# TensorE's jump over a skipped code block, written as explicit blocks with a branch prefetch hint ahead of it

## The diff under test

`If`/`Else` on PE is replaced by three named blocks per instance, `plain`, `flagged` and `joined`, and a conditional branch between the first two. Both copies now end in a branch to `joined`. In the plain copy a place is marked 12 slots before its end, and the branch at the end carries a prefetch hint with that place. The slots themselves, their order and all other engines are as they were.

```diff
+HINT_AHEAD = 12
...
                 any_flag = pe.value_load(flags_of(k)[:, H + hg:H + hg + 1])
-                with pe.If(any_flag == 0):
+                plain, flagged, joined = (f"heads{n}_{what}" for what in ("plain", "flagged", "joined"))
+                end = (n + 1) * NG - AHEAD
+                pe.br_cond(any_flag == 0, plain, flagged)
+                with nc.body(plain, valid_engines=[mybir.EngineType.PE]):
                     pe.sem_inc(s_mx["scores"], NMP * HG)
                     pe.sem_inc(s_mx["turned"], HG)
-                    slots(n * NG - AHEAD, (n + 1) * NG - AHEAD, False)
-                with pe.Else():
+                    slots(n * NG - AHEAD, end - HINT_AHEAD, False)
+                    over_flagged = pe.mark_branch_hint_location()
+                    slots(end - HINT_AHEAD, end, False)
+                    pe.br(joined).branch_hint(over_flagged)
+                with nc.body(flagged, valid_engines=[mybir.EngineType.PE]):
                     maxima(n)
-                    slots(n * NG - AHEAD, (n + 1) * NG - AHEAD, True)
+                    slots(n * NG - AHEAD, end, True)
+                    pe.br(joined)
+                nc.switch_bb(joined)
```

## The computation

```python
x = x + attn_a(layernorm(x))     # 16 heads of 16 channels, causal softmax over 2048 tokens
x = x + ffn(layernorm(x))        # sigmoid(xr @ Wr) * (relu(xk @ Wk)**2 @ Wv), token-shifted inputs
x = x + attn_b(layernorm(x))     # softmax(k k^T) over normalised, scaled keys
x = x + ffn(layernorm(x))
```

## The kernel as it stood

| what | value |
|---|---|
| median of 3 runs | 3419.71 us |
| span of the profiled execution | 3426.7 us |
| PE matmul busy | 2995.8 us (87%) |
| ScalarE (ACT) busy | 2226.8 us (65%) |
| VectorE (DVE) busy | 1443.0 us (42%) |
| GpSimd (POOL) busy | 831.3 us (24%) |
| chain that ended last | PE 72%, DVE 13%, issue 9%, ACT 3% |

### Its profile

How to read it: one execution, slowest core, us unless ns; L and a number is a source line. 1 busy time by engine, 2 the same in 40 slices (tenths; PEclk the granted TensorE clock), 3 DMA queues, 4 the chain that set the end, 5 groups by cost and what they waited for, 6 DMA issues and landing times.

```text
span 3426.7 us, 99594 instructions
## 1 busy us (share of the span) xinstructions
PE 2995.8 (87%) x42980; PEld 1325.4 (39%) x42980; DVE 1443.0 (42%) x3534; ACT 2226.8 (65%) x2487; POOL 831.3 (24%) x1278
## 2 busy tenths in 40 slices
PE   7799988988998699986998888998898887998887
PEld 3333333333433244443443444343333333433343
DVE  5322235455454552334333323445445545422344
ACT  2578866676776377673776666776666664777552
POOL 4111122332322122221222121323233221311111
PEclk9899999999999799997999999999999998999988
DMA  5222212221221123222221222221222211222111
GB/s 139 80 74 72 78 42 69 67 71 57 73 62 49 50 59 95 61 63 63 83 72 57 76 74 81 61 60 50 68 67 70 72 54 33 67 64 77 43 41 49
DMA packets 229870, 226.13 MB, mean 66 GB/s; under 512 B 33221, under 2 KB 212933, under 8 KB 229320
## 3 DMA queue, kind: packets, MB, share of 16 engines
q1 hardware_dynamic: 228504, 217.47, 22.2%
q10 hardware_dynamic: 816, 0.79, 0.1%
HBM read 146.80 MB, written 71.32 MB: 64 GB/s over the span
## 4 chain that ended last, share of the span: by engine, by line
PE 72%; DVE 13%; issue 9%; ACT 3%; SPq 1%; DMA 1%; POOL 0%; DVEq 0%; ACTq 0%; POOLq 0%
PE ps L856 45%; PE ps L1063 24%; ACT probs L812 3%; PE ps L868 3%; DVE pmax L1357 2%; DVE ln_st L1129 2%; DVE xn L1138 2%; DVE nw_u L1119 1%; DVE nw_u L1121 1%; DVE nw_y L1123 1%; DVE x_buf L1250 1%; DVE ln_mv L1132 1%; DVE o_blk L1399 1%; PE ps L966 0%; DVE nw_y L1114 0%
## 5 line engine op out<-in xcount | busy, mean ns | idle before, releaser
L812 ACT ACTIVATE probs<-ps 128x1024 f32<-128x1024 f32 x2176 | 2077.9, 1093 | 823.9 <-PE ps L856 820.5
L856 PE MATMUL ps<-q_st,k_st 99*32 99x384 bf16 (+3 forms) x20480 | 1287.4, 356 | 110.4 <-issue 93.3
L1063 PE MATMUL ps<-probs,v_st 128*17 128x512 f32 (+3 forms) x10240 | 1222.5, 550 | 100.8 <-issue 74.6
L856 PEld LDWEIGHTS ps<-q_st,k_st 99*32 99x32 bf16 x20480 | 568.4, 97 | 925.5 <-issue 534.8
L715 POOL TENSOR_SCALAR_AFFINE_SELECT probs<-probs 128x256 f32<-128x256 f32 (+1 forms) x896 | 406.0, 468 | 1648.0 <-ACT probs L812 1640.3
L1063 PEld LDWEIGHTS ps<-probs,v_st 128*17 128x17 f32 x10240 | 295.1, 100 | 389.5 <-issue 181.1
L1399 DVE STREAM_TRANSPOSE o_blk<-ps 128x512 f32<-128x512 f32 x128 | 90.7, 709 | 449.9 <-PE ps L1063 448.0
L856 PE MATMUL ps<-xT,wT 128*32 128x512 f32 x2048 | 253.8, 615 | 1.8 <-issue 1.8
L1250 DVE TENSOR_TENSOR x_buf<-x_buf,ps 128x512 f32<-128x512 f32 x64 | 43.7, 683 | 397.8 <-PE ps L856 397.8
L868 PE MATMUL ps<-ident,xn 128*128 128x128 f32 x512 | 97.5, 323 | 117.1 <-DVE o_blk L1399 58.5
L639 POOL TENSOR_TENSOR parts<-rest,parts 128x512 bf16<-128x512 f32 x96 | 119.1, 1240 | 227.6 <-DVE parts L1161 227.6
(11 more groups left out here) (136 smaller groups left out, 2174.3 us busy)
## 6 DMA issues: line engine op xcount, KB each, us to landing
part_a<-parts SPq DMA_DIRECT2D x192, 128.0 KB
x_buf<-in_L_attn_a_X SPq DMA_DIRECT2D x32, 512.0 KB, 4.6
q_st<-part_a SPq DMA_DIRECT2D x128, 128.0 KB
o_chan<-o_out SPq DMA_DIRECT2D x64, 256.0 KB, 2.3
o_in<-o_chan SPq DMA_DIRECT2D x64, 256.0 KB, 4.4
q_st<-part_b SPq DMA_DIRECT2D x128, 128.0 KB
k_st<-part_a SPq DMA_DIRECT2D x64, 192.0 KB, 2.9
part_b<-parts SPq DMA_DIRECT2D x96, 128.0 KB
```

The lines of the kernel that those rows point to most:

```text
L812: nc.scalar.activation(probs[:, g % NP_BUF, :], ps[:, bk:bk + 2, :].rearrange("p a n -> p (a n)"), ACT.Exp, scale=SCALE[ATT[g // (NHG * NG ...
L856: last = pe.matmul(o[c:c + 32], kt[:, c:c + 32], q, **how)
L1063: last = pe.matmul(ps[32 * j:32 * j + VW, bank, q0:q0 + w], v_st[:, k % 2, kb, hg * HG + j, :], p, start=(kb == 0), stop=(kb >= TB * qc), ...
```

## Forecast, written ahead of the run

PE was taken to bound the kernel, busy for 87% of the span. From 3420 us, 90 us of jump gaps came off and 10 us of that went to waits, giving 3340 us, range 3315 to 3425, 8 times in 10.

## Measured

The kernel now needs 3.0% less time.

The changed kernel took 3313.1 us (median of four runs, 3309.06 to 3316.82); the kernel before took 3418.5 us beside it. The ratio is 0.9695, with a 95% interval of 0.9672 to 0.9718: 105 us, or 3.1%, faster. The profiled executions span 3426.7 us before and 3310.9 us after, 115.8 us apart; the profiled execution before was the longest of the four runs of that kernel.

A forecast was written before the change was run, and what follows sets the result against it.

The forecast's parts named there:

- The 3.85 us of "issue" at the end of a plain copy: PE's gap between last projection and next score matmul: charged to the jump's code fetch, with flag load and branch hidden.
- the whole 90 us of the jumps' gaps: Score and projection matmuls' issue waits, 99.3 us: 3.2 us for each of 28 jumps taken off, 90 us in all.
- The gap lies on the path: Behind the jump, PE's work and the DVE layer norms it waits for would move up together; no separate size.
- The 55.7 us in front of the row maxima stay: Waits in front of the row maxima, where PE jumps to the flagged copy: 55.7 us expected unchanged.
- 10 us go to waits for ACT and DVE: Of the 90 us, 10 us were let go to waits for ACT and DVE that the gap had hidden.
- The flagged path's own branch to the next instruction: New branch ending the flagged copy: at most 4 x 3.85 = 15 us if a whole refetch, more likely little.
- The way to the other side: Hint inactive or its block pushed out: 28 gaps stay, 3420 + 28 + 15 = 3463 us; slower given 0.09.
- the 1 us that it gave to each early fetch: In the 3463 us case, each early fetch stalls the instruction stream about 1 us, 28 us in all.

## Afterwards

### Why the prediction had the cause of the gap right and left out the clock

The main cause of the outcome: the hint shortened the 28 jumps over the flagged copies from 4.05 to 1.20 us on average (113 to 33.5 us in all). That took 81 us of idle time off PE, and with it 26 to 45 us of busy time (by which executions are compared) that PE's matmuls had lost by running at half clock behind most of the gaps. With the hint taken away and the explicit blocks kept, the kernel took 3419.0 us, as before (3420.0 us). With the hint kept and about the same idle time put back by register loads (91.2 us) it took 3430.9 us beside 3422.6, and PE's busy time was back at 2997.9 us (2995.8 before, 2950.6 after).

- *The 3.85 us of "issue" at the end of a plain copy belong to the jump, not to the flag load behind it.* Right. The trace has the jump of that place at 4.25 us and the flag load at 0.30 us; when the jump began PE still had 1.4 us of matmuls to run, and this hid the difference.
- *The hint takes off the whole 90 us of the jumps' gaps.* Wrong in size, and no run shows such a term. The waits it was taken from fell by 67.0 us. They had been divided by 28 jumps, but only 24 of the 28 stand in them; the other four stand in the waits in front of the row maxima. And nine of the 28 jumps still took 2.3 to 3.6 us; seven of them left gaps of 1.8 to 3.1 us in these waits, such as 2.02 us at the jump that began at 1417 us. A hint some way ahead was reckoned to be enough. It was 12.7 to 17.0 us ahead, and still the fetches of those nine jumps started between 0.50 us before the start of the jump and 1.05 us after it. With the hint 24 slots ahead the same nine jumps stayed long and the time was 3309.2 us. With register loads that moved the code, other jumps were long.
- *The gap lies on the path, and the work behind it moves up.* Right. In the chain that ended last before, all 28 gaps stand as pieces of "issue", those at the 24 joins between plain copies 2.80 to 5.91 us long. Behind the 3.85 us from 1469.60 us come the score, product and projection matmuls (the last from 1475.37 us), DVE's layer norm (`ln_st` from 1478.03 us, `xn` until 1484.14 us) and PE's next matmuls from 1484.91 us. At the join of the fourth plain copy the layer norm started 12.20 us after the copy's last projection matmuls before (447.08 and 434.88 us) and 7.30 us after them in the changed kernel (423.85 and 416.55 us).
- *The 55.7 us in front of the row maxima stay.* Wrong. They fell to 42.0 us. The instance before a flagged one ends in a hinted jump as well, and its gap and that of the branch to the flagged copy stand in one wait; the four jumps in question fell from 16.1 to 5.8 us in all. With these 13.7 us the idle time removed was 80.7 us, 9 us short of the 90. That two errors of size came out so close to it is luck.
- *10 us go to waits for ACT and DVE that the gap hid.* Right in size, not in place: waits for POOL rose by 10.6 us (3.5 to 14.1), waits for ACT fell by 2.2 us, and those for DVE changed by under 1 us in all.
- *The clock was left out of the sum.* This is the step that put the forecast out: a term of 26 to 45 us was put at nothing. A gap was priced at its own length, though matmuls behind the gaps mostly ran at the lower level: sixteen score matmuls took 1.90 us behind a 4.10 us gap and 1.05 us in the same place without one, at a granted clock of 0.53 against 1.00. The trace of before held this, but not at the one join that the forecast was read from: behind its gap of 3.85 us, at 1473.45 us, the sixteen matmuls took 1.05 us. At 21 of the 24 joins between plain copies the clock was at the lower level for over 1 us of the first 3.5 us. That the time still came within 2 us of the forecast's range is partly luck, as the idle time that was 9 us short made up for some of the clock.
- *The flagged path's own branch to the next instruction costs little, at most 15 us.* The profile has no record of such a branch executed, and with all branches of the blocks present and no hint the time was that of before. It cost nothing that can be measured.
- *The way to the other side (the hint does not act, 3463 us)* did not come about. The time after is accounted for without the 1 us that it gave to each early fetch, and even without the hint nothing was added.

The sum as it should have stood: 81 of idle time, plus 26 to 45 of clock, less about 10 of new waits, 97 to 116 us. Measured were 105.4 us between the medians and 115.8 us between the profiled executions.

### What to carry to other kernels

An idle gap on PE can cost its own length and, behind it, matmuls at a lower clock (0.53 over the first 3.5 us behind the gap of 4.10 us). Look at the granted clock in the 10 us behind several such gaps, and not behind one, and add what the slower matmuls lose to the price. Here 80.7 us of idle time came with 26 to 45 us lost to slower matmuls. A jump over a long block of unrolled code shows as "issue" in front of the first instruction behind it. If code that falls through at the same place has no gap, suspect the fetch of the target, and try a branch hint; here it took the 28 jumps from 113 to 33.5 us.

### What the runs showed of the hardware

- An unhinted jump over a copy of the slots took 3.3 to 4.6 us on PE. A hinted one took 0.3 to 0.5 us where the last 16 KB fetch had started 1.9 us or more before the jump began.
- Hints about 13 and 25 us ahead gave the same nine long jumps (33.5 and 32.1 us for all 28), with the fetches at the same places of the program; 3 slots, mostly 4.7 us, gave 36.2 us, with four fetches later than with 12 slots and one of these jumps clearly late.
- With 28 hinted jumps 382 blocks of 16 KB were fetched, without hints 411; with the hint 3 slots ahead 386.
- Here the clock's price of a gap hardly grew with its length: with eight register loads behind each join PE's busy time was 47.3 us above that of the changed kernel, with sixteen 56.8 us, while the idle time rose by 91.2 and 190.5 us.
- Which hinted jumps stayed long changed when loads moved the code. With the hint equally far ahead (mostly 13.4 us) nine were over 2 us in the changed kernel, eight (only three of them the same) with eight register loads added for each instance, and seven with sixteen.
- Open: what fixes the place at which the hinted target's fetch takes its turn. That it is a boundary of the 16 KB blocks fits these runs and is not shown, as no trace has the addresses.
